# A recommender kernel: one more chunk per tile split by VectorE and ScalarE, with longer rings and the MLP's weights in an idle buffer

## What was changed

Layer 0's seventh chunk, which was plain, becomes a split group of its own, of one chunk, behind the other three. A tile has 15 split and 9 plain groups in place of 14 and 10. The ring of split groups in SBUF has five places in place of four, the plain ring six in place of five; the PSUM ring keeps two, and its index now depends on the tile's parity. The gathers that GpSimd issues between its products are spread over nine products in place of ten. The large weights of the MLP and its dense input get no SBUF of their own any more: they are loaded into the half of `x0_pairs` that the last tile doesn't use, and so their load is issued one evacuation later, behind the second rounding of layer 1 in the last tile.

```diff
-GROUPS = [[("s", 0, 2), ("s", 2, 2), ("p", 6, 1), ("s", 4, 2)],
+GROUPS = [[("s", 0, 2), ("s", 2, 2), ("s", 4, 2), ("s", 6, 1)],
...
-SPLIT_RING = 4
+SPLIT_RING = 5
 PSUM_RING = 2
-PLAIN_RING = 5
+PLAIN_RING = 6
...
-GATHERS_AFTER = [(0, 1), (1, 2), (2, 3), (3, 4), (4, 9), (9, 9), (9, 9), (9, GJ), (GJ, GJ), (GJ, GJ)]
+GATHERS_AFTER = [(0, 1), (1, 2), (2, 3), (3, 9), (9, 9), (9, 9), (9, GJ), (GJ, GJ), (GJ, GJ)]
...
-FIRST_GATHERS_AFTER = [(0, 0)] * PL[1] + [(0, 8), (8, 8), (8, 9), (9, 9), (9, GJ), (GJ, GJ)]
+FIRST_GATHERS_AFTER = [(0, 0)] * (PL[1] - 1) + [(0, 8), (8, 8), (8, 9), (9, 9), (9, GJ), (GJ, GJ)]
...
-        wt1_sb = sb("wt1_sb", [P, 2, H1])[:, :, :]
-        wt2_sb = sb("wt2_sb", [P, H1 // P, H2])[:, :, :]
-        wt1d_sb = sb("wt1d_sb", [DIM, H1])[:, :]
-        dense_sb = sb("dense_sb", [DIM, BATCH])[:, :]
+        spare = x0_pairs[:, TILES % 2]
+        wt1_sb = spare[:, 0:2, :]
+        wt2_sb = spare[:, 2:4, :].rearrange("p a (b n) -> p (a b) n", n=H2)
+        wt1d_sb = spare[0:DIM, 4, :]
+        dense_sb = spare[0:DIM, 5, :]
...
-        def split_buffer(g, parity):
-            return (S[0] + g + parity * S_TILE) % SPLIT_RING
-        def psum_buffer(g):
-            return (S[0] + g) % PSUM_RING
-        def plain_buffer(g):
-            return (PL[0] + g) % PLAIN_RING
+        def split_buffer(g):
+            return (S[0] + g) % SPLIT_RING
+        def psum_buffer(g, parity):
+            return (S[0] + g + parity * S_TILE) % PSUM_RING
+        def plain_buffer(g, parity):
+            return (PL[0] + g + parity * P_TILE) % PLAIN_RING
...
-                if is_last(t):
-                    for out, source in ((dense_sb, dense), (wt1d_sb, wt1[2 * P:, :]),
...
-                        load(out, source, mlp_loaded)
                 for i in range(S[1]):
                     round_group(1, i, s, i, parity)
                     if i == 1 and not (isinstance(t, int) and t == 0):
                         evacuate2(before, 1 - parity, s)
+                        if is_last(t):
+                            for out, source in ((dense_sb, dense), (wt1d_sb, wt1[2 * P:, :]),
...
+                                load(out, source, mlp_loaded)
```

More of the change, by code:

```diff
@@ L77 @@
 S_TILE, P_TILE = sum(S), sum(PL)
-SPLIT_RING = 4
+SPLIT_RING = 5
 PSUM_RING = 2
-PLAIN_RING = 5
-assert P_TILE % PLAIN_RING == 0
+PLAIN_RING = 6
+assert S_TILE % SPLIT_RING == 0 and 2 * P_TILE % PLAIN_RING == 0 and S_TILE % PSUM_RING == 1
 EARLY_QUADS = 2
@@ L129, in build @@
         w0m_sb = staging[:, CHUNKS0 + 2 * CHUNKS:2 * CHUNKS0 + 2 * CHUNKS, :]
-        w_plain = [sb(f"w{i}_plain", [P, PL[i], WIDE, LAYER]) for i in range(3)]
+        w_plain = [sb(f"w{i}_plain", [P, PL[i], WIDE, LAYER]) if PL[i] else None for i in range(3)]
         w_hi = [sb(f"w{i}_hi", [P, S[i], WIDE, LAYER], F32R) for i in range(3)]
@@ L321, in multiply @@
                 xk = x0_other if layer == 0 else xk_sb
-                nc.gpsimd.tensor_tensor(plain[:, plain_buffer(g), 0:k, :], x0_pairs[:, parity, c:c + k, :],
+                nc.gpsimd.tensor_tensor(plain[:, plain_buffer(g, parity), 0:k, :], x0_pairs[:, parity, c:c + k, :],
                                         over_chunks(xk[:, parity, :], k), ALU.mult).then_inc(plain_ready, 1)
@@ L417, in round_group @@
                 k = of_kind("s", layer)[i][1]
-                buf = split_buffer(g, parity)
+                buf = split_buffer(g)
                 act.wait_ge(split_ready, s + (g + 1))
@@ L422, in round_group @@
                     act.wait_ge(split_used, s + (g + 1 - SPLIT_RING))
-                nc.scalar.copy(prod_hi[:, buf, 0:k, :], split[:, psum_buffer(g), 0:k, :]).then_inc(hi_ready, 1)
+                nc.scalar.copy(prod_hi[:, buf, 0:k, :], split[:, psum_buffer(g, parity), 0:k, :]).then_inc(hi_ready, 1)
             lower, upper = slice(0, HALF), slice(HALF, P)
@@ L466, in tile @@
                 before = (t - 1) if isinstance(t, int) else act.snap(t - 1)
-                if is_last(t):
-                    for out, source in ((dense_sb, dense), (wt1d_sb, wt1[2 * P:, :]),
-                                        (wt1_sb, wt1[0:2 * P, :].rearrange("(c p) n -> p c n", p=P)),
-                                        (wt2_sb, wt2.rearrange("(c p) n -> p c n", p=P)),
-                                        (wt3_sb[:, :], wt3), (bt1_sb[:, :], bt1), (bt2_sb[:, :], bt2)):
-                        load(out, source, mlp_loaded)
                 for i in range(S[1]):
@@ L477, in tile @@
                         evacuate2(before, 1 - parity, s)
+                        if is_last(t):
+                            for out, source in ((dense_sb, dense), (wt1d_sb, wt1[2 * P:, :]),
+                                                (wt1_sb, wt1[0:2 * P, :].rearrange("(c p) n -> p c n", p=P)),
+                                                (wt2_sb, wt2.rearrange("(c p) n -> p c n", p=P)),
+                                                (wt3_sb[:, :], wt3), (bt1_sb[:, :], bt1), (bt2_sb[:, :], bt2)):
+                                load(out, source, mlp_loaded)
                     if i == S[1] - 2 and not is_last(t):
@@ L529, in split_weights, with multiply @@
                 last.then_inc(w_split, 1)
-            def multiply(layer, i, s, g, parity):
+            def multiply(layer, i, s, g, parity, x0_parity):
                 c, k = of_kind("s", layer)[i]
@@ L535, in multiply @@
                     dve.wait_ge(lo_ready, s + (g + 1 - PSUM_RING))
-                nc.vector.tensor_tensor(split[:, psum_buffer(g), 0:k, :], x0_pairs[:, parity, c:c + k, :],
-                                        over_chunks(xk_ps[parity][:, :], k), ALU.mult).then_inc(split_ready, 1)
+                nc.vector.tensor_tensor(split[:, psum_buffer(g, parity), 0:k, :], x0_pairs[:, x0_parity, c:c + k, :],
+                                        over_chunks(xk_ps[x0_parity][:, :], k), ALU.mult).then_inc(split_ready, 1)
             def rest(layer, i, s, g, parity):
                 k = of_kind("s", layer)[i][1]
-                buf = split_buffer(g, parity)
+                buf = split_buffer(g)
                 dve.wait_ge(hi_ready, s + (g + 1))
-                nc.vector.tensor_tensor(prod_lo[:, buf, 0:k, :], split[:, psum_buffer(g), 0:k, :],
+                nc.vector.tensor_tensor(prod_lo[:, buf, 0:k, :], split[:, psum_buffer(g, parity), 0:k, :],
                                         prod_hi[:, buf, 0:k, :].bitcast(F32), ALU.subtract).then_inc(lo_ready, 1)
@@ L560, in _ @@
                 dve.wait_ge(quad_in[0][of_kind("s", 0)[i][0] // QUAD], QUAD_INC)
-                multiply(0, i, S[0], i - S[0], 0)
+                multiply(0, i, S[0], i - S[0], 0, 0)
                 if i:
@@ L573, in tile @@
                     dve.wait_ge(quad_in[parity][of_kind("s", 1)[i][0] // QUAD], quads)
-                    multiply(1, i, s, i, parity)
+                    multiply(1, i, s, i, parity, parity)
                     if i:
@@ L582, in tile @@
                     dve.wait_ge(quad_in[1 - parity][0], next_quads)
-                    multiply(0, 0, s, g, 1 - parity)
+                    multiply(0, 0, s, g, parity, 1 - parity)
                     rest(1, S[1] - 1, s, g - 1, parity)
@@ L586, in tile @@
                         dve.wait_ge(quad_in[1 - parity][of_kind("s", 0)[i][0] // QUAD], next_quads)
-                        multiply(0, i, s, g + i, 1 - parity)
+                        multiply(0, i, s, g + i, parity, 1 - parity)
                         rest(0, i - 1, s, g + i - 1, parity)
@@ L597, in tile @@
                 for i in range(S[2]):
-                    multiply(2, i, s, g + i, parity)
+                    multiply(2, i, s, g + i, parity, parity)
                     if i:
@@ L619, in contract @@
                     if kind == "p":
-                        slot = plain_buffer(p_before + g)
+                        slot = plain_buffer(p_before + g, parity)
                         pe.wait_ge(plain_ready, p + (p_before + g + 1))
@@ L627, in contract @@
                     else:
-                        buf = split_buffer(s_before + g, parity)
+                        buf = split_buffer(s_before + g)
                         pe.wait_ge(hi_ready, s + (s_before + g + 1))
```

## What the kernel has to compute

```python
e = stack([tbl_f[ids[:, f]] for f in range(39)], axis=1)      # 512 x 39 x 16
x0 = xk = e
for idx, (W, b) in enumerate(params):                         # 39 x 39 x 128, 39 x 64 x 128 twice
    z = einsum('bhd,bkd,hks->bsd', x0, xk, W) + b[None, :, None]
    z = relu(z)
    if idx != 2:
        xk = z[:, :64, :]
        direct.append(z[:, 64:, :])
    else:
        direct.append(z)
h = concatenate([sum(concatenate(direct, axis=1), axis=-1), dense_ctx], axis=1)
h = maximum(h @ W_top1 + b_top1, 0)
h = maximum(h @ W_top2 + b_top2, 0)
y = h @ W_top3
```

## The kernel as it stood

| what | value |
|---|---|
| time, median of 3 runs | 642.78 us (642.56 to 644.59) |
| time of the profiled execution | 642.25 us |
| its span in the profile | 640.4 us |
| TensorE (PE) busy | 597.6 us, 93% |
| VectorE (DVE) busy | 552.5 us, 86% |
| GpSimd (POOL) busy | 518.6 us, 81% |
| ScalarE (ACT) busy | 348.0 us, 54% |
| chain that ended last, shares of the span | PE 87%, POOL 8%, issue 2%, DMA 2% |
| granted TensorE clock, mean | 0.995 |

### Profiler output for the unedited kernel

One profiled execution on the slowest core, in us unless ns is written; L12 is line 12 of the kernel. 1 busy time (PEld: TensorE's weight loads), 2 busy tenths in 40 slices (PEclk: granted clock), 3 DMA queues, 4 the chain that ended last, 5 costly groups with the idle time before them and its releaser, 6 DMA issues.

```text
span 640.4 us, 7593 instructions
## 1 busy us (share of the span) xinstructions
PE 597.6 (93%) x2004; PEld 377.0 (59%) x2004; DVE 552.5 (86%) x498; ACT 348.0 (54%) x433; POOL 518.6 (81%) x340
## 2 busy tenths in 40 slices
PE   0069899999999999999999999999999999999998
PEld 0046566666656666666666666666666666666553
DVE  1379979999999999999999999999999999999550
ACT  3254636565564747466555747465655647465322
POOL 5678999989898998989899998989898956748250
PEclk9989999999999999999999999999999999999999
DMA  9678181644628091735637190825537180902000
GB/s 224 183 265 320 23 316 48 244 131 153 219 72 299 16 337 21 271 101 176 197 108 263 35 337 3 298 74 203 170 141 230 62 307 0 327 17 71 1 0 0
DMA packets 74957, 100.25 MB, mean 157 GB/s; under 512 B 16033, under 2 KB 30369, under 8 KB 74946
## 3 DMA queue, kind: packets, MB, share of 16 engines
q1 hardware_dynamic: 65248, 94.18, 42.8%
q10 hardware_dynamic: 4578, 4.66, 2.7%
q0 software_dynamic: 5120, 1.29, 1.7%
HBM read 94.10 MB, written 6.00 MB: 156 GB/s over the span
## 4 chain that ended last, share of the span: by engine, by line
PE 87%; POOL 8%; issue 2%; DMA 2%; SPq 1%; ACT 0%; POOLq 0%
PE acc L623 38%; PE acc L632 30%; PE acc L637 15%; POOL gathered L313 5%; POOL plain L322 3%; PE split L692 1%; DMA gathered<-tables,rows_now 1%; DMA x_scratch<-gathered 1%; PE split L647 1%; DMA ids_sb<-ids 0%; PE acc L647 0%; SPq L249 0%; PE xk_ps L647 0%; PE split L643 0%; PE xk_ps L697 0%
## 5 line engine op out<-in xcount | busy, mean ns | idle before, releaser
L322 POOL TENSOR_TENSOR plain<-x_pairs,xk_sb 128x1024 f32<-128x1024 f32 x144 | 341.0, 2393 | 44.2 <-ACT xk_sb L428 43.2
L423 ACT CAST prod_hi<-split 128x1024 fp32r<-128x1024 f32 x224 | 223.7, 1014 | 200.8 <-DVE split L536 197.6
L536 DVE TENSOR_TENSOR split<-x_pairs,xk_ps 128x1024 f32<-128x1024 f32 x224 | 273.3, 1227 | 34.6 <-DMA x_pairs<-x_scratch 8.0
L623 PE MATMUL acc<-plain,w_plain 128*128 128x512 f32 x608 | 286.3, 595 | 3.0 <-POOL plain L322 3.0
L545 DVE TENSOR_TENSOR prod_lo<-split,prod_hi 128x1024 fp32r<-128x1024 f32 x224 | 272.3, 1219 | 14.0 <-ACT prod_hi L423 14.0
L632 PE MATMUL acc<-prod_hi,w_lo 128*128 128x512 f32 x448 | 236.4, 528 | 37.6 <-ACT prod_hi L423 37.6
L313 POOL DMA_INDIRECT gathered<-tables,rows_now x160 | 154.0, 962 | 47.1 <-issue 32.7
L632 PE MATMUL acc<-prod_hi,w_hi 128*128 128x512 f32 x448 | 177.1, 395 | 0.0
L623 PEld LDWEIGHTS acc<-plain,w_plain 128*128 128x128 f32 x608 | 115.1, 190 | 93.0 <-issue 76.2
L637 PE MATMUL acc<-prod_lo,w_hi 128*128 128x512 f32 x448 | 140.5, 395 | 0.0
L632 PEld LDWEIGHTS acc<-prod_hi,w_lo 128*128 128x128 f32 x448 | 85.3, 190 | 85.8 <-issue 72.0
(11 more groups left out here) (31 smaller groups left out, 49.0 us busy)
## 6 DMA issues: line engine op xcount, KB each, us to landing
x_pairs<-x_scratch SPq DMA_DIRECT2D x80, 1024.0 KB, 7.2
x_scratch<-gathered SPq DMA_DIRECT2D x64, 72.0 KB
gathered<-tables,rows_now POOLq DMA_INDIRECT x160
x_other<-x_scratch SPq DMA_DIRECT2D x32, 80.0 KB
x_other<-x_scratch SPq DMA_DIRECT2D x16, 96.0 KB
x_scratch<-gathered SPq DMA_DIRECT2D x64, 6.0 KB
wt_sb<-wt ACTq DMA_DIRECT2D x2, 512.0 KB, 4.5
x_scratch<-gathered SPq DMA_DIRECT2D x16, 54.0 KB
```

What stands on the lines that cost most here:

```text
L322: nc.gpsimd.tensor_tensor(plain[:, plain_buffer(g), 0:k, :], x0_pairs[:, parity, c:c + k, :], over_chunks(xk[:, parity, :], k), ALU.mult). ...
L423: nc.scalar.copy(prod_hi[:, buf, 0:k, :], split[:, psum_buffer(g), 0:k, :]).then_inc(hi_ready, 1)
L536: nc.vector.tensor_tensor(split[:, psum_buffer(g), 0:k, :], x0_pairs[:, parity, c:c + k, :], over_chunks(xk_ps[parity][:, :], k), ALU.mult ...
L623: last = nc.tensor.matmul(out, w_plain[layer][:, g, j, :], plain[:, slot, j, :], start=start, stop=False)
```

## Timing with the edit

The edit cost 2.9% of the run time.

The changed kernel takes 662.06 us (median of 4 runs, 660.95 to 663.39), against 642.99 us for the kernel before in the same comparison: ratio 1.0292, 95% interval 1.0274 to 1.0310. The profiled execution took 660.95 us, its span is 659.1 us, 18.7 us more than before.

A forecast was written before the change was run, and what follows sets the result against it. The prediction took VectorE to set the period, about 37.1 us, with TensorE waiting. Its terms, 642.8 + 18.2 (fourteen tiles) - 1.4 (start) + 0.4 (MLP load), gave 660.0 us, range 653 to 664.5 us, slower 0.92.

The forecast's parts named there:

- The main cause: VectorE, each tile: one product and one rest more, each 128x512, both about 1.3 us, with no slack to absorb them.
- TensorE as the bound before: Kernel before, where the change acts: TensorE looks like the bound, but VectorE is just as full, 35.75 us a tile.
- the forecast of 1.3 us: VectorE, each tile: the extra product and rest, overlapping a little back to back, together take about 1.3 us.
- TensorE's own gain: TensorE, each tile: a split chunk at 0.69 us replaces a plain one at 0.86 us, saving 0.17 us, 2.5 us in all.
- What 512 columns cost on VectorE: VectorE: one 128x512 operation takes about 0.69 us, between 0.42 us for 256 elements and 1.22 us for 1024.
- The wait of 0.35 us: VectorE's longest idle, behind ScalarE: won't absorb the extra work, as ScalarE's chain moves along with VectorE's extra product.
- VectorE sets the period: Each tile after the change: VectorE's work sets the pace, at about 35.75 + 1.3 = 37.1 us.
- TensorE's wait: TensorE, each tile: it waits for layer 2's first rest from VectorE; no size given.
- The start: About two of sixteen tiles: GpSimd sets the pace, its missing product saves about 1.4 us; the other fourteen cost 18.2 us.
- The MLP's load: End of the kernel: the later load of the MLP's weights falls ahead of its use, at most 0.5 us; 0.4 us summed.
- The other side: Rival: VectorE's lead and longer ring absorb the work, TensorE stays the bound and keeps 2.5 us, 640.3 us; faster 0.05.

## Looking back

### Why the prediction was right, and which term was wrong

**The main cause.** Below, the period is the time from one tile to the next, a mean over 13 tiles. VectorE gets a product and a rest (the subtraction that gives `prod_lo`) of 128x512 more per tile, and there was no room for them in the period. In the trace the stretch of VectorE that holds them grows from 3.46 to 4.80 us, by 1.34 us, and the tile's period from 35.73 to 37.05 us, by 1.32 us; 13 such periods are 17.2 of the 18.7 us that the span grew by. With two products of that size added to VectorE alone, and groups and rings as before, the kernel went from 643.4 to 654.9 us. This was the forecast: a period of 37.1 us and a time of 660 us, measured 662.06 us. The two operations themselves take 1.21 us from start to start. The rest of the 1.34 us comes from a gap that I hadn't counted: the new product waits until the rest ahead of it has freed a place in the PSUM ring, which has two, and starts 1.32 us after that rest's start, where an instruction that doesn't wait starts after 1.14 us. The place of the new group in layer 0 isn't the cause: with the group second in place of last the kernel still took 660.96 us.

**TensorE as the bound before.** I wrote that TensorE looked like the bound but that VectorE was just as full. That held: before, TensorE was busy for all 35.75 us of a period, and two products of 1.2 us together added to VectorE alone made the period 0.82 us longer. But it held for a reason that I hadn't seen. With a part of layer 1's evacuation and the evacuation of layer 2 each moved behind one more rounding in ScalarE's order, the changed kernel had a period of 36.27 us, with VectorE alone on the chain. Less the 1.34 us of the new work this gives an estimate of 34.93 us for VectorE in the kernel before, 0.80 us below TensorE's 35.73 us. Two delays behind ScalarE, 0.78 us together in the changed kernel and with waits as long in the one before (0.35 and 0.29 us of idle, against 0.32 and 0.30 us), filled that room. By the same estimate the change would have cost 0.54 us a tile, and not 1.32 us, had both kernels had ScalarE's other order; the kernel before wasn't run with it. So the forecast of 1.3 us has some luck in it.

**TensorE's own gain.** The forecast was 0.17 us a tile, by a plain chunk at 0.86 us against a split one at 0.69 us. It can't be seen until VectorE is out of the way: with VectorE's work on the chunk cut to 16 of 512 columns and ScalarE's order altered TensorE was full again, at a period of 35.47 us against 35.73 us. That is 0.26 us, 0.09 us more than forecast, and the difference isn't explained. The Trainium skill, in "FP8 and Floating Point Precision" (TensorE Precision Notes), says that true FP32 takes four passes through the array; the trace is near that, as a plain chunk takes 0.86 us, or 0.215 us for each of four passes, and the three passes of a split chunk take 0.69 us, 0.23 us each.

**What 512 columns cost on VectorE.** From 256 and 1024 columns I put a 512-column operation at 0.69 us; it is 0.70 us in the record, and 0.61 us from start to start. The Trainium skill, in "VectorE: DVE Perf Modes" (The TRN2 errata), gives an fp32 `tensor_tensor` of N columns as (N+151)/0.96 ns, and the trace agrees: 0.69 and 1.22 us by it, 0.70 and 1.23 us in the rows.

**The wait of 0.35 us.** I said that it wouldn't absorb the extra work, since ScalarE rounds layer 0's last group before it evacuates layer 1. It is 0.32 us after the change, and the evacuation starts 3.68 us behind the last two-chunk product of layer 0 where it was 2.36 us. What I took for a detail is a second chain, as long as VectorE's own: with VectorE's part of the extra chunk cut to 16 columns the period fell by 0.52 us, not by 1.03 us, because the wait grew to 0.69 us. With ScalarE's order altered as well the same cut took 0.80 us off the period, down to TensorE's own. So "VectorE sets the period" is too short: VectorE's work and two delays behind ScalarE's evacuations set it together. With the delays alone removed the kernel took 648.9 us, with a period of 36.27 us, which is 0.54 us above the kernel before and all VectorE's.

**TensorE's wait.** I said that TensorE would wait for layer 2's first rest. It does, but first and for longer it waits for ScalarE's rounding of that group: 0.98 us of idle in the tile looked at, 1.0 us in the mean, then 0.22 us for the rest. Behind that gap TensorE works through layer 2 without a pause, and ScalarE stands for 2.47 us until TensorE has finished before it can evacuate layer 2. VectorE's second wait, 0.30 us, comes from there. This is how TensorE can have 61% of the chain that ended last while the work added on VectorE sets the time: VectorE is the longer path in layers 1 and 0, TensorE in layer 2.

**The start: wrong.** I counted fourteen tiles at 1.3 us, 18.2 us, and took 1.4 us off because GpSimd, which I held to set the pace in the first two tiles, loses a product there. The thirteen periods from tile 1 to 14 gave 17.2 us, and by tile 1 the kernel was 1.47 us late, not 1.4 us early. The evacuation of layer 1 began 2.34 us later in tile 0 (65.18 against 62.84 us), and on the way to tile 1 only 0.87 us of it was made up. About 1 us of that is the first layer 0, whose evacuation starts at 41.05 in place of 40.09 us; the rest is VectorE, which goes through layer 1 of tile 0 and the layer 0 behind it without a wait too. That error of nearly 3 us at the start, less 1 us for the tile counted too many, is most of the distance from 660 to 662 us.

**The MLP's load.** I allowed 0.4 us. Moved alone it made no difference, 643.36 us against 643.75 us: its issue holds ScalarE for 2.77 us, but 4.66 us of idle behind it take that up.

**The other side.** A faster kernel, 640.3 us, needed VectorE's lead and the longer ring to absorb the extra work. A lead pays for a delay once; here the delay comes in every tile, and the place where VectorE must be on time, the start of layer 2, comes in every tile as well. The longer rings weren't tried alone; they add no time that shows, as TensorE was full again with all of them in place.

### What to carry to other kernels

When work moves from one engine to a balanced partner, cost it on the partner's timeline over one whole period, start to start, and not by the share of busy time: VectorE showed 1.6 us of idle in a period of 35.75 us, yet 1.2 us more work on it alone lengthened the period by 0.8 us. Ask of each short wait on that timeline whether its releaser stands behind the engine's own work in program order; then it moves along and is no reserve. And a delay that looks like part of an engine's load may be the order of a third engine's queue: here two moves in ScalarE's order took 13 us off the changed kernel, though they still left it slower than before.

### What the runs showed of the hardware

On VectorE a following instruction that waits for nothing starts about 0.09 us before the record of the one ahead ends (1.14 us from start to start for a record of 1.23 us), while one that waits for the completion of the instruction right ahead starts 1.32 us after the start of that one (a record of 1.22 us). So a wait of 0.32 us of idle cost 0.38 us (2.68 us from the products' start to the rest's, against 2.30 us without it), and a ring of two places, in which each product waits for the rest just ahead, leaves some 0.19 us of gap at each such product; two independent products placed there took 1.20 us and delayed what followed by only 1.01 us. GpSimd's products of 128x1024 kept their mean of 2.39 us although VectorE was busier (572.8 against 552.5 us).
